# A selective-scan block: other groups of channels and states, delta through DRAM, B multiplied time-major

**Profiler page.** How to read it: one execution, slowest core, us unless ns; L and a number is a source line. 1 busy time by engine, 2 the same in 40 slices (tenths; PEclk the granted TensorE clock), 3 DMA queues, 4 the chain that set the end, 5 groups by cost and what they waited for, 6 DMA issues and landing times. The chain is left out here.

```text
span 2982.6 us, 35840 instructions
## 1 busy us (share of the span) xinstructions
PE 2246.6 (75%) x8313; PEld 1080.2 (36%) x8313; DVE 2582.1 (87%) x3968; ACT 1536.2 (52%) x2698; POOL 2010.7 (67%) x1538
## 2 busy tenths in 40 slices
PE   4878888788878787777788878878887732899940
PEld 2333333333333333333333323333332232799930
DVE  3999999999999999999999999999999664455753
ACT  4556555555555555555555655565555201456631
POOL 2867767767776676768676767676767337463776
PEclk9989898989998899899898989898988655899975
DMA  6111111111111111111111111111111045676842
GB/s 217 42 37 29 29 36 36 29 36 35 36 28 37 36 42 29 38 39 39 36 30 36 36 36 29 36 42 32 41 31 34 14 119 179 231 256 232 259 125 65
DMA packets 126367, 204.92 MB, mean 69 GB/s; under 512 B 18189, under 2 KB 60425, under 8 KB 125833
## 3 DMA queue, kind: packets, MB, share of 16 engines
q1 hardware_dynamic: 117704, 173.71, 20.7%
q0 software_dynamic: 8192, 16.79, 2.0%
q10 hardware_dynamic: 256, 12.06, 1.2%
HBM read 98.67 MB, written 48.78 MB: 49 GB/s over the span
## 5 line engine op out<-in xcount | busy, mean ns | idle before, releaser
L488 POOL TENSOR_TENSOR hs<-hs,Crep 128x1024 f32<-128x1024 f32 x512 | 1238.9, 2421 | 352.5 <-DVE hs L946 331.3
L696 ACT ACTIVATE D<-D,negA 128x512 f32<-128x512 f32 x1024 | 674.0, 660 | 768.0 <-PE D L1161 751.7
L1171 PE MATMUL U<-stackU,sel 128*128 128x512 f32 x1024 | 638.6, 628 | 138.8 <-DVE dbx L931 117.0
L1161 PE MATMUL D<-stackD,sel 128*128 128x512 f32 x1024 | 507.3, 495 | 301.4 <-DVE hs L946 298.7
L931 DVE TENSOR_TENSOR dbx<-U,Brep 128x512 f32<-128x512 f32 x1024 | 679.8, 671 | 36.4 <-PE U L1171 36.0
L946 DVE TENSOR_TENSOR_SCAN hs<-D,carry,dbx 128x512 f32<-128x512 f32 x512 | 650.0, 1273 | 18.5 <-PE Y L1183 18.2
L946 DVE TENSOR_TENSOR_SCAN hs<-D,dbx 128x512 f32<-128x512 f32 x512 | 618.5, 1211 | 5.1 <-PE Y L1183 4.4
L1171 PEld LDWEIGHTS U<-stackU,sel 128*128 128x128 f32 x1024 | 208.2, 203 | 698.5 <-DVE dbx L931 463.5
L1161 PEld LDWEIGHTS D<-stackD,sel 128*128 128x128 f32 x1024 | 210.7, 206 | 622.3 <-DVE hs L946 578.5
L1183 PE MATMUL Y<-hs,red 128*32 128x512 f32 x2048 | 312.2, 681 | 3.7 <-POOL hs L488 3.7
L1102 PE MATMUL W<-x2T,Wk 128*128 128x512 f32 x512 | 263.4, 619 | 5.0 <-DVE Wk L881 5.0
(11 more groups left out here) (202 smaller groups left out, 3194.1 us busy)
## 6 DMA issues: line engine op xcount, KB each, us to landing
w1s<-w1tab_scratch SPq DMA_DIRECT2D x46, 512.0 KB, 3.8
wbuf<-wtab_scratch SPq DMA_DIRECT2D x46, 450.0 KB, 4.5
stackD<-dhi SPq DMA_DIRECT2D x128, 128.0 KB, 2.3
stackD<-dlo SPq DMA_DIRECT2D x128, 128.0 KB, 2.4
stackU<-uhi SPq DMA_DIRECT2D x128, 128.0 KB, 2.3
stackU<-ulo SPq DMA_DIRECT2D x128, 128.0 KB, 2.4
xtile<-xg_scratch SPq DMA_DIRECT2D x46, 256.0 KB, 2.8
yg_scratch<-ytile SPq DMA_DIRECT2D x46, 256.0 KB, 2.4
```

The costliest lines, as they stand in the source:

```text
L488: nc.gpsimd.tensor_tensor(h, h, Crep[:, u % 2:u % 2 + 1, :].to_broadcast([P, 2, CH]), ALU.mult) \
L696: nc.scalar.activation(D[:, k, :], D[:, k, :], ACT.Exp, scale=negA[:, at:at + 1]) \
L1161: nc.tensor.matmul(D[:, to, :], sel[:, k, :], stackD[:, q, :], start=True, stop=True) \
L1171: nc.tensor.matmul(U[:, s % 2, :], sel[:, k, :], stackU[:, q, :], start=True, stop=True) \
```

**Timings so far.**

| | before |
|---|---|
| median of 3 runs | 2985.71 us |
| profiled execution's own time | 2984.4 us |
| its span in the profile | 2982.6 us |
| VectorE busy | 2582.1 us (87%) |
| TensorE busy | 2246.6 us (75%) |
| GpSimd busy | 2010.7 us (67%) |
| ScalarE busy | 1536.2 us (52%) |
| mean granted TensorE clock | 0.875 |

**Computes.**

```python
xp, z = split(layer_norm(x) @ W_in + b_in)               # 256 channels each
xp = silu(causal_conv(xp, 4 taps))
dt, Bm, Cm = split(xp @ W_xproj)                         # 64, 16, 16
delta = softplus(dt @ W_dt + b_dt)                       # steps x 256
dA  = exp(delta[..., None] * A)                          # steps x 256 x 16
dBx = delta[..., None] * Bm[:, :, None, :] * xp[..., None]
h = dA[t] * h + dBx[t];  y[t] = sum over the 16 states of h * Cm[t]
y = (y + xp * D) * silu(z);  out = x + y @ W_out + b_out
```

**Modification.** A group is now 32 channels by 4 states; a unit has four rounds of eight groups. Delta is written to DRAM and read back four times into `Drep`, already replicated, and serves all four rounds; C goes the same way into `Crep`. u is turned by TensorE so that time lies on the partitions; there B is a scale per partition, and the product is made by ScalarE (three of the four states of a round) and VectorE (one of the four); TensorE turns each group back into PSUM, from where the scan reads it. The D term becomes a matrix product with a diagonal that starts the sum in `Y`. The splits into high and low parts are gone. The order of the work around the slots is stated by one clock, with some of the steps at other slots than before.

```diff
-HRING, XRING, DRING = 8, 8, 3
+HRING = 8
...
+DEEP = 4
+ROUNDS = NS // 4
+RSLOTS = GROUPS // ROUNDS
+FIRST, LAST = -72, 124
+TD = 1
...
+        def spread_c(b, u, r):
...
+            for n in range(4):
+                at = 4 * r + n
+                sp.dma_start(Crep[32 * n:32 * n + 32, r, :], cR[u % 2, at:at + 1, :].to_broadcast([32, CH])) \
+                    .then_inc(crep_loaded[r].sem, 16)
+        def store_delta(b, u, half):
...
+            sp.dma_start(dR[half], lg[:, half, :]).then_inc(d_stored[half].sem, 16)
+
+        def spread_delta(b, u, half):
+            sp.wait_ge(d_stored[half].sem, d_stored[half].at(b, 16 * (u + 1)))
+            sp.sem_inc(sp_ticks.sem, 1)
+            sp.wait_ge(da_ready.sem, da_ready.at(b, GROUPS * u - 4 + 4 * half))
+            sp.sem_inc(sp_ticks.sem, 1)
+            for n in range(4):
+                sp.dma_start(Drep[32 * n:32 * n + 32, 4 * half:4 * half + 4, :],
+                             dR[half].rearrange("(q d) t -> d q t", q=4)).then_inc(drep_loaded[half].sem, 16)
...
 # ScalarE
-        def split_delta(b, u, half):
-        def split_u(b, u, half):
-        def take_b(b, u):
-        def take_c(b, u):
...
+        def take_bt(b, u):
+            act.wait_ge(bt_mm.sem, bt_mm.at(b, u + 1))
+            act.wait_ge(b_made.sem, b_made.at(b, GROUPS * (u - 1)))
+            nc.scalar.activation(BT[:, u % 2].rearrange("p t n -> p (t n)"), W[:, 1, 0:4 * NS], ACT.Copy) \
+                .then_inc(bt_ready.sem, 1)
+        def take_u(b, u, half):
+            act.wait_ge(ut_mm.sem, ut_mm.at(b, NH * u + half + 1))
+            act.wait_ge(b_made.sem, b_made.at(b, GROUPS * (u - 1)))
+            nc.scalar.activation(uT[:, u % 2, :, P * half:P * half + P],
+                                 W[:, half, :].rearrange("p (t d) -> p t d", d=P), ACT.Copy).then_inc(ut_ready.sem, 1)
+
+        def times_b(b, u, r, k):
+
+            t, n = divmod(k, 4 - TD)
+            if k == 0:
+                act.wait_ge(ut_ready.sem, ut_ready.at(b, NH * (u + 1)))
+                act.wait_ge(bt_ready.sem, bt_ready.at(b, u + 1))
+                act.wait_ge(b_made.sem, b_made.at(b, GROUPS * u + RSLOTS * (r - 1)))
+            nc.scalar.activation(uB[:, r % 2, t, :, 32 * n:32 * n + 32],
+                                 uT[:, u % 2, t, :].rearrange("p (g c) -> p g c", c=32), ACT.Copy,
+                                 scale=BT[:, u % 2, t, 4 * r + n:4 * r + n + 1]).then_inc(uba_ready.sem, 1)
...
         def decay(b, s):
...
-            act.wait_ge(drep_ready.sem, drep_ready.at(b, s + 1))
-            nc.scalar.activation(D[:, k, :], D[:, k, :], ACT.Exp, scale=negA[:, at:at + 1]) \
+            if g in (0, 4):
+                act.wait_ge(drep_loaded[g // 4].sem, drep_loaded[g // 4].at(b, 64 * (u + 1)))
+            act.wait_ge(h_ready.sem, h_ready.at(b, s - DEEP + 1))
+            nc.scalar.activation(da[:, s % DEEP, :], Drep[:, k, :], ACT.Exp, scale=negA[:, at:at + 1]) \
                 .then_inc(da_ready.sem, 1)
...
+        def step(b, s, before, after):
+            unit, whole, slot = clock(b, s, before, after)
+            if at := slot(-2):
+                decay(*at)
+            for r in range(ROUNDS):
+                for i in range(6):
+                    if at := unit(RSLOTS * r - 9 + i):
+                        per = 4 * (4 - TD)
+                        for k in range(per * i // 6, per * (i + 1) // 6):
+                            times_b(*at, r, k)
...
 # VectorE
-        def low_delta(b, u):
-        def scan_input(b, s):
...
-            nc.vector.tensor_tensor(dbx[:, s % XRING, :], U[:, s % 2, :], Brep[:, u % 2, :], ALU.mult) \
-                .then_inc(dbx_ready.sem, 1)
+        def times_b(b, u, r, k):
...
+            nc.vector.tensor_scalar(uB[:, r % 2, t, :, 32 * n:32 * n + 32],
+                                    uT[:, u % 2, t, :].rearrange("p (g c) -> p g c", c=32),
+                                    BT[:, u % 2, t, 4 * r + n:4 * r + n + 1], None, ALU.mult).then_inc(ubd_ready.sem, 1)
...
         def scan(b, s):
...
-            nc.vector.tensor_tensor_scan(directed(hs[:, s % HRING, :], d), directed(D[:, decay_buffer(s)[0], :], d),
-                                         directed(dbx[:, s % XRING, :], d), initial, ALU.mult, ALU.add) \
+            nc.vector.tensor_tensor_scan(directed(hs[:, s % HRING, :], d), directed(da[:, s % DEEP, :], d),
+                                         directed(bb[:, s % DEEP, :], d), initial, ALU.mult, ALU.add) \
                 .then_inc(h_ready.sem, 1)
 
         def gate_y(b, u, half):
...
-            nc.vector.scalar_tensor_tensor(Y[:, :], xp2[:, u % 2, half, :], halfD[:, 2 * d + half:2 * d + half + 1],
-                                           Y[:, :], ALU.mult, ALU.add).then_inc(yd_ready.sem, 1)
...
 # TensorE
-        def replicate_delta(b, s):
-        def replicate_u(b, s):
-        def product_b(b, u, half):
-        def product_c(b, u, half):
...
+        def turn_back(b, s):
...
+            pe.wait_ge(h_ready.sem, h_ready.at(b, s - DEEP + 1))
+            for t in range(4):
+                last = nc.tensor.transpose(bb[:, s % DEEP, P * t:P * t + P], uB[:, r % 2, t, k, :], ident[:, :])
+            last.then_inc(b_made.sem, 1)
+
+        def skip(b, u, half):
+
             d, _ = unit_of(u)
...
+            pe.wait_ge(yg_ready.sem, yg_ready.at(b, NH * (u - 1) + half + 1))
+            nc.tensor.matmul(Y[:, half, :], diagD[:, 2 * d + half, :], xp2[:, u % 2, half, :],
+                             start=True, stop=False, skip_group_check=True).then_inc(skip_mm.sem, 1)
```

More of the change, by code:

```diff
@@ L36 @@
 UNITS = 2 * NCH
-CPG = P // NS
-GPH = P // CPG
-GROUPS = NH * GPH
+GROUPS = DI * NS // P
 SLOTS = UNITS * GROUPS
@@ L300, in dram_row, with clock, unit, whole @@
         return view[b] if isinstance(b, int) else view[bass.ds(b, 1), :, :, :].rearrange("o p t d -> (o p) t d")
+    def clock(b, s, before, after):
+        def unit(rel):
+            u, r = divmod(s - rel, GROUPS)
+            if r or u < -UNITS or u >= 2 * UNITS:
+                return None
+            if u < 0:
+                return (b - 1, u + UNITS) if before else None
+            if u >= UNITS:
+                return (b + 1, u - UNITS) if after else None
+            return b, u
+        def whole(rel):
+            k, r = divmod(s - rel, SLOTS)
+            if r or (k < 0 and not before) or (k > 0 and not after) or abs(k) > 1:
+                return None
+            return b if k == 0 else b + 1 if k > 0 else b - 1
+        def slot(rel):
+            n = s - rel
+            if n < 0 or (n >= SLOTS and not after):
+                return None
+            return (b, n) if n < SLOTS else (b + 1, n - SLOTS)
+        return unit, whole, slot
     block = ctx.enter_context(nc.Block())
@@ L318, in _ @@
         load(rows[C_BV:C_BV + 1, :], bv.rearrange("(a c) -> a c", a=1))
-        load(rows[C_A:C_A + 2 * GROUPS, :], A_log.rearrange("d (g c) n -> (d g) (c n)", c=CPG))
+        for d in range(2):
+            load(a_raw[:, d], A_log[d].rearrange("(h p) n -> p h n", p=P))
         load(win_raw, W_in.rearrange("d p c -> p d c"))
@@ L338, in load_x, with store_c @@
             sp.dma_start(xn[:, :, :], dram_row(x_rows, b)).then_inc(x_loaded.sem, 16)
-        def stacks(b, u, half):
-            sp.wait_ge(drep_ready.sem, drep_ready.at(b, GROUPS * (u - 1) + GPH * (half + 1)))
+        def store_c(b, u):
+            sp.wait_ge(dbl_ready.sem, dbl_ready.at(b, u + 1))
             sp.sem_inc(sp_ticks.sem, 1)
-            sp.wait_ge(urep_ready.sem, urep_ready.at(b, GROUPS * (u - 1) + GPH * (half + 1)))
-            sp.sem_inc(sp_ticks.sem, 1)
[L347 to L359, removed]
@@ L367, in store_x3 @@
             sp.dma_start(dram_row(x3_rows, b), x3[:, :, :]).then_inc(x3_stored.sem, 16)
[L368 to L386, removed]
+        def step(b, s, before, after):
+            unit, whole, slot = clock(b, s, before, after)
+            for half in range(NH):
+                if at := unit(-6 + 4 * half):
+                    spread_delta(*at, half)
+                if at := unit(-18 + half):
+                    store_delta(*at, half)
+            if at := unit(-28):
+                store_c(*at)
+            for r in range(ROUNDS):
+                if at := unit(-22 + RSLOTS * r):
+                    spread_c(*at, r)
+            if (row := whole(-98)) is not None:
+                load_x(row)
+            if (row := whole(190)) is not None:
+                load_residual(row)
+            if (row := whole(242)) is not None:
+                store_x3(row)
+            if (row := whole(250)) is not None:
+                sp.wait_ge(x3_stored.sem, x3_stored.at(row, 16))
+                sp.sem_inc(sp_ticks.sem, 1)
+        for s in range(FIRST, SLOTS):
+            step(0, s, False, True)
         with nc.sync.Fori(1, ROWS - 1) as b:
[L388 to L391, removed]
+            for s in range(SLOTS):
+                step(b, s, True, True)
```

(313 more changed lines are left out.)

550 lines of the change are left out of this document (141 added, 409 removed).

**Outcome.** New time over old: 0.936, so faster.

The changed kernel takes 2795.4 us (median of 4 runs, 2790.4 to 2797.0) against 2983.7 us before (median of 4 runs as well): a ratio of 0.936, 95% interval 0.9345 to 0.9375, or 188 us less. The forecast was 2780 us.

A forecast was written before the change was run, and what follows sets the result against it. VectorE was taken to pace the recurrences before, ScalarE to be busiest after: about 1.9 us plus 0.15 to 0.2 us of unevenness makes 2.06 us a slot. Saving 1024 x 0.2 = 205 us gave 2780 us, range 2610 to 2960 us.

The forecast's parts named there:

- VectorE bounded the kernel before: Recurrence stage: VectorE paces it, busy 97% of a 2.26 us slot, with ScalarE at 56% and GpSimd at 70%.
- taking the product with B from it pays: Recurrence slots: VectorE loses its 0.67 us product with B in every slot; forecast gain 1024 x 0.2 = 205 us.
- ScalarE's 1.9 us: ScalarE's work per recurrence slot after the change, summed as 1.27 - 0.12 + 0.05 + 0.7 = about 1.9 us.
- 0.16 us of waits: Uneven running in the recurrence slots, added to ScalarE's time as 0.15 to 0.2 us, giving 2.06 us a slot.
- The size of VectorE's new product: VectorE in the recurrences gains half a 128x256 product per slot, the product put at 0.45 us.
- about 1.7 us: VectorE's share of a recurrence slot after the change: 2.20 - 0.67 - 0.07 + 0.22 us.
- That ScalarE becomes the busiest engine: Recurrence slots: ScalarE keeps its 0.66 us decay, gains 1.5 products a slot, and reaches about 1.9 us.
- its 0.05: A term of +0.05 us in the forecast's sum for ScalarE's slot time, 1.27 - 0.12 + 0.05 + 0.7.
- That scans would wait for ScalarE's bursts: Softplus, table loads and z gate bunch on ScalarE, decays are issued two slots ahead; scans wait, part of 0.15 to 0.2 us.
- TensorE was said to stay off the path: TensorE gives up two replications, 0.63 + 0.49 us a slot, for four 128x128 transposes, and does not limit the slot.
- The danger that was named: ScalarE's bursts and delta loads, due within about four slots, stop scans in each unit: 2.35 us a slot, about 3080 us.
- TensorE's transposes, put at 0.14 us each: Four 128x128 transposes a slot on TensorE in the recurrences, at 2.2/16 = 0.14 us each.

**Why the forecast held, and which of its steps did not.**

**The main cause.** The kernel became 188 us faster because VectorE, which was busy 97% of the recurrences, has 0.37 us less to do in each of the 1024 slots (2.20 to 1.83 us busy); half of that came back as idle time (0.06 to 0.24 us), which leaves 0.19 us a slot. With a 0.41 us product, whose result nobody reads, added to VectorE in every slot, and all else as changed, the kernel took 2956.6 us: 86% of the gain was gone.

**That VectorE bounded the kernel before, and that taking the product with B from it pays**: right. The forecast of 2.06 us a slot met 2.07, and 2780 us met 2795. But steps behind that number were wrong, and that it came so close was luck: the sum had ScalarE's 1.9 us and 0.16 us of waits, where the slot measured ScalarE's 1.79 us and 0.28 us beyond it. One error was 0.11 us too much, the other 0.12 us too little.

**The size of VectorE's new product.** It was put at 0.45 us, for which no row was given, and that made VectorE's share "about 1.7 us" a slot. It measured 0.69 us, and VectorE's share 1.83; half a product a slot makes 0.12 us of the difference. Alone the product takes 0.33 us; when GpSimd is in its product with C it waits until that ends, up to 2.4 us. The trace of before had the same sign to read: an add of 128x512 with both operands in SBUF took 1.65 us on average, beside 0.67 us for the products of the same size with an operand in PSUM. The 63 of these adds that the timeline of before lists one by one all end 0.54 to 0.56 us after an instruction of GpSimd's ends. Their group, 500 to 1500 us:

```profile
L914 DVE TENSOR_TENSOR lg<-lg,w1p 128x512 f32<-128x512 f32 x28 | 46.2, 1650 | 0.0
```

With the product's operand read from PSUM instead (other data, the same count, issued just ahead of the next scan), none took more than 0.49 us and the kernel took 2650.9 us. That is 145 us less than the changed kernel, out of the 191 us that leaving VectorE's products out altogether gives. The Trainium skill, page "SBUF — State Buffer", section "Who interferes with whom", says that a `tensor_scalar` can run in a mode that takes both of VectorE's pairs of SBUF ports, one of which is shared with GpSimd, and that whichever engine issues first keeps the pair for its whole instruction. The trace agrees: the 145 long products that start inside a GpSimd product with C all end 0.14 to 0.16 us after it (one at 1169.28 against 1169.14 us).

**That ScalarE becomes the busiest engine**, at about 1.9 us a slot: it did not. ScalarE measured 1.79 us a slot, VectorE 1.83. The terms were about right, but the sum left out that neighbouring instructions overlap. A product of 128x256 takes 0.497 us where 0.5 was put, and a decay 0.714 us where 0.66 was put; on the timeline a pair of products takes 0.90 us. Added up group by group, ScalarE's instructions went from 1.35 to 2.00 us a slot, a rise of 0.64 us where the sum had 0.63 (its 0.05 is named for nothing, and 1.5 products of 0.5 us make 0.75 where it has 0.7, which comes to the same); its busy time went only from 1.28 to 1.79. With two of ScalarE's three products left out the kernel gained only 77 us (2718.2), and ScalarE then waited for scans; with VectorE's products left out it gained 191 us (2604.3). In that last kernel ScalarE is busy 94%, more than any other engine; that it then paces the slots is likely, but no run shows it.

**That scans would wait for ScalarE's bursts, 0.15 to 0.2 us a slot**: only in part. VectorE's idle time came out at 0.24 us, but the trace puts 76 of the 115 us idle in 1000 to the sum over the states on TensorE, which frees the ring of 8 scan outputs; TensorE was said to stay off the path, and that step failed. It is busy 78% of the time, but its list is in order, the sum stands behind other matmuls, and its transposes wait in turn for scans to free their four buffers. With the ring lengthened from 8 to 16 that wait was gone by name and the kernel gained 31 us (2764.6); VectorE's products then met GpSimd more often, 0.79 us on average.

**The danger that was named**, that delta's way through DRAM would be late: the loads landed 4.6 us after issue (256 KB each, median), and the decays waited for them 0.6 us in 1000. TensorE's transposes, put at 0.14 us each, took 0.17 (331 us for 1932).

What stays open: how much of VectorE's remaining idle time belongs to ScalarE's softplus and how much to the order of TensorE's list. No run separates the two.

**What to carry to other kernels.**

Move work off the engine that is busy 97%, but price what is left on it by rows with the same operands in the same memories: here VectorE's product with everything in SBUF waited for GpSimd where a product of the same form and the scan, with an operand in PSUM, did not, and the median of a group (0.33 us) hides what the mean (0.69 us) shows. When two engines come out within a few per cent of each other, expect part of any relief to return as waits between them: here 0.37 us off VectorE gave 0.19 us a slot, its products left out (0.28 us) gave 0.17, and 0.38 us off ScalarE gave 0.07. Then look at which buffer or which in-order list carries the wait before lengthening it.

**What the runs showed of the hardware that was not expected.**

- From PSUM the 128x256 product with a scale per partition takes 0.447 to 0.487 us, from SBUF 0.317 us at best. The faster form was the slower choice here: on average 0.69 us from SBUF beside GpSimd, 0.46 us from PSUM. The Trainium skill, page "VectorE: DVE Perf Modes", section "Why PSUM operands drop a tier", has it that an operand in PSUM rules the two-port mode out; the two shortest times agree with that.
- The wait falls mostly on VectorE here: GpSimd's product with C of 128x1024 measured 2.34 to 2.87 us in the changed kernel, median 2.37, while VectorE's product stretched from 0.32 to 2.41 us.
